# The residual base and the scaling of the gate and up weights go from ScalarE to GpSimd

### What does this kernel compute?

```
xn = layernorm(x)                                   # (16, 512, 256), no affine part
h0 = rmsnorm(xn, norm1_w)
h  = xn + mixer(h0)                                 # in-projection, convolution, recurrence, gate, out-projection
hn = rmsnorm(h, norm2_w)
a  = h + (silu(hn @ gate_w.T) * (hn @ up_w.T)) @ down_w.T
s  = xn @ Win + bin_
b  = einsum(relu(s[..., None] * W1 + b1), W2) + b2  # 64 units of 16
return x + a + (b @ Wout + bout)
```

### Which lines change?

GpSimd gets `layer_norm`, once for each sequence, and `scale_gate_up`, once for each half of the weights, as `tensor_scalar` multiplications with the same operands. ScalarE's calls of them are gone. The places in the lists of calls differ from those that ScalarE had.

```diff
 @block.gpsimd
+            def layer_norm(b):
+                eng.wait_ge(ev["ln_ready"][b], 3 - b)
+                eng.wait_ge(ev["xr_ready"][b], NT)
+                for t in range(NT):
+                    ins = nc.gpsimd.tensor_scalar(res[b][:, t], xr[b][:, t], ratio[b][:, t:t + 1], None, ALU.mult)
+                ins.then_inc(ev["xn_ready"][b], 1)
...
+            def scale_gate_up(k):
+                if k == 0:
+                    eng.wait_ge(ev["load_last"], all_last)
+                    eng.wait_ge(ev["load_gu"], 16)
+                nc.gpsimd.tensor_scalar(wgu_raw[:, k], wgu_raw[:, k], n2[:, k:k + 1], None, ALU.mult).then_inc(ev["gu_scaled"], 1)
...
             clear_sources(2)
             clear_sources(0)
             clear_sources(1)
+            layer_norm(0)
             layer_norm_scales(1)
             source_differences(0)
+            layer_norm(1)
             norms(0)
             output_differences(0)
...
             state_sources(0)
             output_differences(1)
+            scale_gate_up(0)
+            scale_gate_up(1)
             norms(1)
             source_differences(1)
             gate(0, 0)
...
 @block.scalar
-            def scale_gate_up(k):
-                if k == 0:
-                    eng.wait_ge(ev["load_last"], all_last)
-                eng.wait_ge(ev["load_gu"], 16)
-                act(wgu_raw[:, k], wgu_raw[:, k], ACT.Copy, scale=n2[:, k:k + 1]).then_inc(ev["gu_scaled"], 1)
...
-            def layer_norm(b):
-                eng.wait_ge(ev["ln_ready"][b], 3 - b)
-                eng.wait_ge(ev["xr_ready"][b], NT)
-                for t in range(NT):
-                    ins = act(res[b][:, t], xr[b][:, t], ACT.Copy, scale=ratio[b][:, t:t + 1])
-                ins.then_inc(ev["xn_ready"][b], 1)
...
             softplus(0)
-            layer_norm(0)
             logarithms(0)
...
             tap(1, "BC")
-            layer_norm(1)
             first_sources_by_head()
...
             gate_input(1, 1)
-            scale_gate_up(0)
             token_squares(1)
...
             tokens(0, 3)
-            scale_gate_up(1)
             gate_up_high_parts(1)
```

### What does the profiler show before the change?

One profiled execution on the slowest core, in us unless ns is written; L12 is line 12 of the kernel. 1 busy time (PEld: TensorE's weight loads), 2 busy tenths in 40 slices (PEclk: granted clock), 3 DMA queues, 4 the chain that ended last, 5 costly groups with the idle time before them and its releaser, 6 DMA issues.

```text
span 186.1 us, 2921 instructions; the slowest of 8 cores (180.0 to 186.1 us)
## 1 busy us (share of the span) xinstructions
PE 163.6 (88%) x994; PEld 132.5 (71%) x994; DVE 124.7 (67%) x281; ACT 104.0 (56%) x176; POOL 70.0 (38%) x82
## 2 busy tenths in 40 slices
PE   3549597799983799899898999999999999999994
PEld 1137385668853598689676998888788888888882
DVE  2936899868999969967998297688909450111610
ACT  2047999769969969999615334479423620113100
POOL 8572120267403502777349903800262174000000
PEclk9955899669996579999999999999999999999999
DMA  5862223800555720000564070000000000000032
GB/s 146 217 175 3 2 3 54 271 4 2 91 135 154 238 87 4 4 4 15 93 168 125 0 226 4 0 2 4 2 0 4 0 0 0 0 4 0 0 127 98
DMA packets 25167, 11.45 MB, mean 62 GB/s; under 512 B 17536, under 2 KB 24128, under 8 KB 25152
## 3 DMA queue, kind: packets, MB, share of 16 engines
q1 hardware_dynamic: 23040, 11.00, 23.4%
q10 hardware_dynamic: 2112, 0.26, 0.9%
HBM read 6.53 MB, written 1.05 MB: 41 GB/s over the span
## 4 chain that ended last, share of the span: by engine, by line
PE 54%; DVE 20%; ACT 12%; issue 7%; DMA 4%; SPq 2%; DVEq 0%; ACTq 0%
DVE uz L1107 5%; PE ps_t L1550 4%; DMA idn<-ident 4%; DVE tf_all L1202 4%; PE ps_a L1389 3%; PE ps_a L1550 3%; PE ps_k L1550 3%; PE ps_a L1390 3%; PE ps_a L1397 2%; ACT L790 2%; PE ps_a L1525 2%; PE ps_a L1475 2%; PE ps_k L1525 2%; PE ps_t L1475 2%; PE ps_k L1397 2%
## 5 line engine op out<-in xcount | busy, mean ns | idle before, releaser
L540 POOL TENSOR_TENSOR uz<-yw,uz 128x512 f32<-128x512 f32 x8 | 11.1, 1382 | 31.3 <-DVE yw L1061 31.3
L1389 PE MATMUL ps_a<-xrh,w_hi 128*128 128x512 f32 x34 | 14.8, 435 | 1.0 <-ACT xrh L670 0.7
L1390 PE MATMUL ps_a<-xrh,w_lo 128*128 128x512 f32 x34 | 14.4, 423 | 0.0
L647 ACT ACTIVATE hk<-sf,b1s,w 128x512 f32<-128x512 f32 x16 | 12.7, 811 | 2.9 <-DVE unit_sum L1231 2.9
L1231 DVE SCALAR_TENSOR_TENSOR unit_sum<-hk,w,unit_sum 128x512 f32<-128x512 f32 x15 | 11.8, 787 | 1.2 <-ACT hk L647 1.1
L790 ACT ACT_TABLE_LOAD x9 | 11.5, 1283 | 0.2
L1397 PE MATMUL ps_a<-xrl,w_hi 128*128 128x512 f32 x34 | 11.6, 427 | 0.0
L1389 PE MATMUL ps_t<-xrh,w_hi 128*128 128x512 f32 x20 | 8.5, 426 | 3.4 <-DVE bc L1107 3.4
L1236 DVE TENSOR_TENSOR uz<-ps_k,gs 128x512 f32<-128x512 f32 x2 | 1.4, 692 | 12.9 <-ACT gs L826 12.9
L1389 PE MATMUL ps_k<-xrh,w_hi 128*128 128x512 f32 x18 | 8.0, 445 | 2.1 <-DVE w_lo L982 2.1
L474 POOL TENSOR_TENSOR nrm<-ssr,pos_half 128x8 f32<-128x8 f32 x2 | 3.4, 1682 | 16.1 <-ACT ssr L731 16.1
(11 more groups left out here) (273 smaller groups left out, 480.4 us busy)
## 6 DMA issues: line engine op xcount, KB each, us to landing
rows<-wgu_t SPq DMA_DIRECT2D x1, 1408.0 KB, 6.5
rows<-x SPq DMA_DIRECT2D x4, 256.0 KB, 4.4
TFK<-wi_t SPq DMA_DIRECT2D x1, 1024.0 KB, 10.0
TFK<-tf_all SPq DMA_DIRECT2D x4, 256.0 KB, 3.8
rows<-x SPq DMA_DIRECT2D x2, 512.0 KB, 4.2
wd<-wd_t SPq DMA_DIRECT2D x1, 768.0 KB, 7.3
SFK<-SF SPq DMA_DIRECT2D x12, 64.0 KB, 2.1
TFK<-tf_all SPq DMA_DIRECT2D x4, 192.0 KB, 3.0
```

What stands on the lines that cost most here:

```text
L540: pool_tt(zs[b][:, :, at], yw[:, w % 2], zs[b][:, :, at], ALU.mult).then_inc(ev["yg_done"][b], 1)
L647: act(hk[:, r % 2], sf[:], ACT.Relu, bias=b1s[:, r:r + 1], scale=w1[:, r:r + 1]).then_inc(ev["unit_ready"], 1)
L1389: mm(ps[:], w_hi[:, k, at], xrh[:, k], start=(k == 0), stop=False)
L1390: mm(ps[:], w_lo[:, k, at], xrh[:, k], start=False, stop=False)
```

### How long did it take before?

| | before |
|---|---|
| median of 3 runs | 186.05 us (186.0 to 187.47) |
| profiled execution, slowest core's span | 186.1 us |
| spans of the 8 cores | 180.0 to 186.1 us |
| TensorE busy | 163.6 us (88%) |
| VectorE busy | 124.7 us (67%) |
| ScalarE busy | 104.0 us (56%) |
| GpSimd busy | 70.0 us (38%) |
| shares of the chain of waits | PE 54%, DVE 20%, ACT 12%, issue 7%, DMA 4%, SyncE queue 2% |

### What was predicted before the run?

The chain was taken to run mostly through VectorE and TensorE, with ScalarE often waiting; 0.2 us from the first copies plus 0.4 us from the first scaling gave 0.6 us gained: 185.4 us, range 183.6 to 187.4.

### Faster or slower?

Run time went up by 3.7%.

The kernel after the change took 1.037 times the time of before, with a 95% interval of 1.027 to 1.046: 193.4 us against 186.0 us (these two numbers alone give 1.040, which lies within the interval). Runs in which a part of the chip worked at a lower clock, whichever kernel it ran, are left out of the times; for the last two experiments one run of each kernel was left, so that the spans of the cores at their usual clock are compared there too.

What follows compares the result with a forecast made beforehand.

Steps and rivals of the forecast that it cites:

- GpSimd takes the work into gaps: Copies at 13.0 to 17.35 and 28.4 to 35.84 us, weight passes from 67.0 us, were to fill GpSimd's idle time.
- its sum: Whole kernel: 0.2 us from the first sequence's copies plus 0.4 us from the first scaling, 0.6 us gained.
- The late norms: Second sequence's norms, behind GpSimd's weight passes near 73.5 us: a 0.3 us delay reaching only VectorE's reciprocal at 76.28.
- the estimate: GpSimd's weight passes after 67.0 us: at most 3.2 us per 1408 elements, from a two-operand pass's 2.36 us for 1024.
- The rival that the prediction named: Slow or stretched GpSimd passes delay norms and first gate by 4 us: 188.5 us; slower by over 1% had chance 0.12.
- The first four copies: First sequence's copies, 1.69 us on ScalarE's chain: only about 0.2 us returns, since logarithms need VectorE's step until 23.37 us.
- The second four: Second sequence's copies, ScalarE free at about 50.1 instead of 51.8 us: worth nothing, as softplus already waits for VectorE.
- The 0.4 us for the first scaling: ScalarE's 1.46 us scaling at 71.61 us: later work up to 1.4 us earlier, 0.4 us counted on the chain.

Runs made afterwards that it cites:

- the last two experiments: The change, but GpSimd scales only the first weight half, in 352-element passes or one of 1408, ScalarE the second: 187.47 and 190.28 us; before 187.16.

### Why was the prediction wrong?

The forecast was 185.4 us, a range of 183.6 to 187.4, and a 12% chance of slower; the kernel took 193.4 us against 186.0, 1.037 times as long. **The main cause: two GpSimd passes over 1408 elements, begun at 68.2 us, held VectorE while the chain of waits ran through it.** Four scans took 4.00 us instead of 1.35, and a scan over three columns 2.88 instead of 0.16: 5.4 us in the chain of waits. Behind them TensorE had run out of work, its granted clock was 0.50 from 80 to 84 us instead of 1.00, and what followed up to VectorE's third window took 1.1 to 1.8 us longer, depending on the core. With the two passes back on ScalarE and everything else as changed, the time was 186.5 us, 1.002 times before.

- **"GpSimd takes the work into gaps" is the step that failed.** The prediction put the two passes of the weights where GpSimd idles, and its sum had no term for what they do to VectorE. The gap was real by GpSimd's own timeline: it was idle from 64.6 to 73.2 us. But it was a gap of GpSimd, not of what it shares with VectorE. Just there VectorE stood in the chain without a break from 68.8 to 75.8 us, as the prediction itself said, and I didn't put the two sentences together. With two passes of the same size that read and write data nobody needs, and the real scaling left on ScalarE, the kernel took 193.2 us, and nothing on VectorE waited for the norms: it is the pass itself that costs, not the scaled weights or the norms coming late.
- **The rule.** The Trainium skill, page "SBUF — State Buffer", section "Who interferes with whom", says that a VectorE instruction with two inputs in SBUF contends with a GpSimd instruction that reads SBUF, that one in a two-port mode contends with GpSimd in any case, and that whoever is first has the shared ports for its whole instruction. The traces agree: the scans (two SBUF inputs) ended at 71.65 and 75.51 us, near the ends of the two passes at 72.0 and 76.1; while GpSimd only filled with zeros, the scans kept their 1.35 us, and one-input passes from SBUF to SBUF took 1.24 and 2.63 us instead of 0.43. That these run in a two-port mode is argued only from their speed: 0.43 us, where two-input passes of the same 516 elements take 0.70.
- **The late norms were priced at 0.3 us and hidden.** The prediction had the norms of the second sequence begin at 73.5 us, and said that their delay "reaches only a VectorE reciprocal at 76.28". Two passes took 7.96 us, not the 6.4 of the estimate, and the norms began at 76.13 instead of 73.20 us. That reciprocal is no side matter: before, the chain passed from VectorE to TensorE just behind it, and the norms were ready 1.1 us ahead of it. In the kernel after, the held VectorE came to it only at 81.66 us, 3.6 us behind the norms, so they cost nothing on top. Without the hold they would have: ready 8.5 to 9.9 us behind the first scan, where the reciprocal of before stands at 7.5, they would by this estimate have made it wait 1.0 to 2.4 us. With the passes cut into quarters, each of the first scans lost at most 0.35 us, but the eight short passes took 10.44 us, the reciprocal stood 2.4 to 3.5 us waiting for the norms, and the time was 192.6 us.
- **What taking both away gives.** From the first of the scans to VectorE's third window of the first sequence it is 19.8 us before and 26.4 after. Short passes alone left 26.1 us, and the norms ahead of the second long pass 24.7. Short passes with the norms ahead of the second half left 20.3 to 21.0 us on the five cores where TensorE's granted clock stayed at 1.00, and 22.2 on the three where it fell to 0.50 for a while. The whole kernel still took 194.3 us that way, since the second half then stood ahead of the fourth gate, for which the output projection waits; with the second half back on ScalarE one run took 187.5 us, against 187.2 before.
- **The size of a pass.** 3.85 us were measured for 1408 elements where nothing came in between, against an estimate of at most 3.2, which was taken in proportion from a two-operand pass. The one-operand form on GpSimd is no cheaper for each element than the two-operand one: 3.85 us / 1408 is 2.7 ns, 2.36 us / 1024 is 2.3 ns.
- **The rival that the prediction named had the right first half.** It let GpSimd's passes be "stretched by VectorE's passes beside it" and came to 188.5 us, with the delay running through GpSimd's queue. The direction of the hold was the wrong one: it was VectorE that stood. That reading was open in the trace of before. On three of its cores, the slowest among them, one of the eight feature products of VectorE near 90 us took 1.77 us instead of 0.67 beside a gate of GpSimd of 1.66 us; on the other five the products were not held and the gate took 4.86 us.
- **What held.** The first four copies gave about the 0.2 us of the sum: the logarithms began at 23.35 instead of 23.55 us, of which 0.14 us are theirs. The second four gave nothing: ScalarE's wait for VectorE grew from 1.36 to 2.95 us. The 0.4 us for the first scaling can't be judged, as the hold covers it. With the residual base alone on GpSimd the kernel was as fast as before, so even a harmless move, which took ScalarE's busy time from 104.0 to 100.9 us, was worth nothing measurable.

Not settled is why TensorE's clock fell behind the short passes on some cores and not on others of the same execution, though TensorE had been as idle on both (busy 0.67 and 0.65 us of 2.00). A few short passes with the norms in time cost 0.6 to 1.1 us on VectorE and, where the clock fell, 1.5 us more; the one pair of times (187.5 against 187.2) and the middle spans of the cores (184.6 against 181.8) don't settle what that is in the whole kernel's time.

### What carries over to other kernels?

A gap of GpSimd is free only if VectorE is off the chain in it, or runs instructions that don't share ports with it: look at both timelines in the same microseconds. If a long GpSimd pass must stand beside a busy VectorE, cut it into short ones, and put nothing that another engine waits for behind it in the queue. Here the first alone or the second alone left most of the loss of the stretch, and short passes took GpSimd longer in sum (10.4 us instead of 8.0); the whole kernel came back near its old time only when half of the work also left GpSimd. And compare more than one core: a gate that took 1.66 us on the slowest core took 4.86 on five others of the same execution. When an instruction that nobody touched is longer in the new trace, ask for its min and max by tile: one of 3.05 us among three of 0.39 is a hold, not a slower engine.

### What did the runs show of the hardware?

- A hold ends a little ahead of the end that the GpSimd record gives: the scan issued behind the first pass was over at 71.65 us, the pass's record at 72.0.
- Short passes held VectorE little. Beside eight passes of 352 elements the four scans took 1.59 us instead of 1.35, and VectorE's unbroken run from the scans to `yw` 6.8 to 7.2 us instead of 5.9. The GpSimd passes stretched too, to 1.30 us each where the shortest took 1.16.
- VectorE's instructions issued back to back don't let a GpSimd instruction in between: one gate of 1.27 us took 4.85 us beside eight VectorE products that lasted 3.29 us together. In the profile of before both outcomes stand side by side: on five cores the gate took 4.86 us and the products 3.29, on three the gate 1.66 and the products 4.39. On all eight the record of the gate starts 0.43 to 0.44 us ahead of the first product's, so the order of the records doesn't tell which of the two is held.
- TensorE's granted clock can differ between cores of one execution with the same work: with short passes and the norms between the halves it stayed at 1.00 on five cores and fell to 0.50 for a while on three, and the stretch took 20.3 to 21.0 us and 22.2.
- A GpSimd fill with zeros, which reads nothing, held VectorE's one-input passes for up to 2.2 us (2.63 instead of 0.43).
